# The place of the last quad's attention values in TensorE's order, where attention hands over to the expert network

**Profiler page.** The page is one execution under the profiler, slowest core; times in us unless marked ns, Lnnn a source line. Parts: engine busy times, 40 slices in busy tenths (PEclk is TensorE's granted clock), DMA queues, the critical chain, the costliest instruction groups (busy, mean ns, idle before and its releaser), DMA issues.

```text
span 429.5 us, 8259 instructions
## 1 busy us (share of the span) xinstructions
PE 317.6 (74%) x2117; PEld 236.5 (55%) x2117; DVE 261.6 (61%) x1094; ACT 202.9 (47%) x480; POOL 211.2 (49%) x287
## 2 busy tenths in 40 slices
PE   3676894988898877988757663898886698888500
PEld 2344572655564644656425332598876597887500
DVE  6585873786679676777875227266575255665242
ACT  3262453675457744567335632455543243664331
POOL 7455133773327414755356424553676636655422
PEclk9996896999999699998889957899898798988855
DMA  6701187344998627333000001211111233211131
GB/s 142 111 1 52 39 197 244 95 150 118 283 280 261 201 76 235 90 100 100 2 26 27 2 2 50 63 56 45 40 44 43 77 95 98 71 43 46 61 98 49
DMA packets 34727, 40.92 MB, mean 95 GB/s; under 512 B 4955, under 2 KB 25738, under 8 KB 34410
## 3 DMA queue, kind: packets, MB, share of 16 engines
q1 hardware_dynamic: 31970, 34.86, 28.9%
q0 software_dynamic: 2496, 5.13, 3.7%
q10 hardware_dynamic: 216, 0.41, 0.4%
HBM read 27.13 MB, written 21.98 MB: 114 GB/s over the span
## 4 chain that ended last, share of the span: by engine, by line
PE 42%; DVE 22%; issue 11%; POOL 8%; DMA 6%; ACT 5%; SPq 3%; DVEq 1%; POOLq 0%; ACTq 0%
PE X L980 8%; PE S L992 7%; PE O L829 6%; PE S L812 5%; DVE junk L1303 5%; PE X L794 5%; POOL qx L504 2%; PE M L839 2%; DVE stats_e L1256 2%; DMA probs<-x_rows 1%; POOL x_rows L602 1%; ACT probs L1162 1%; DVEq L1561 1%; DMA qx<-max_out 1%; PE M L870 1%
## 5 line engine op out<-in xcount | busy, mean ns | idle before, releaser
L1303 DVE CUSTOM_DVE_ANT_0 junk<-X,mask 128x512 f32<-128x512 f32 (+3 forms) x256 | 113.6, 486 | 53.6 <-PE X L794 53.1
L1162 ACT ACTIVATE probs<-S 128x512 f32<-128x512 f32 x160 | 90.7, 604 | 84.6 <-PE S L812 84.5
L527 POOL TENSOR_SCALAR_AFFINE_SELECT probs<-probs 128x512 f32<-128x512 f32 (+1 forms) x80 | 44.3, 560 | 112.2 <-ACT probs L1162 109.4
L812 PE MATMUL S<-qx,kx 128*128 128x512 f32 (+3 forms) x256 | 82.2, 388 | 14.1 <-DMA qx<-max_out 5.9
L794 PE MATMUL X<-kx,qx 126*128 126x512 f32 (+3 forms) x256 | 76.4, 358 | 9.1 <-DVE maxes L1303 5.5
L1205 ACT ACTIVATE probs<-X,b_cols 128x128 f32<-128x128 f32 x184 | 52.3, 368 | 54.3 <-PE X L980 54.1
L980 PE MATMUL X<-probs 128*128 128x128 f32 x368 | 56.4, 302 | 19.4 <-DVE probs L1564 14.1
L670 POOL DMA_INDIRECT y_rows<-probs,put_to x46 | 45.9, 998 | 43.2 <-DVE probs L1571 36.1
L980 PEld LDWEIGHTS X<-probs 128*128 128x128 f32 x368 | 50.6, 213 | 22.3 <-DVE probs L1564 21.5
L794 PEld LDWEIGHTS X<-kx,qx 126*128 126x128 f32 x256 | 50.6, 208 | 21.8 <-DVE maxes L1303 13.8
L812 PEld LDWEIGHTS S<-qx,kx 128*128 128x128 f32 x256 | 44.1, 201 | 33.5 <-issue 12.1
(11 more groups left out here) (231 smaller groups left out, 399.2 us busy)
## 6 DMA issues: line engine op xcount, KB each, us to landing
x_rows<-x_rows SPq DMA_DIRECT2D x17, 516.0 KB, 4.8
kx<-k_rows SPq DMA_DIRECT2D x12, 256.0 KB, 3.9
qx<-q_rows SPq DMA_DIRECT2D x48, 64.0 KB, 3.1
probs<-x_rows SPq DMA_DIRECT2D x46, 64.5 KB, 1.9
q_rows<-q_out SPq DMA_DIRECT2D x9, 256.0 KB, 3.0
k_rows<-k_out SPq DMA_DIRECT2D x9, 256.0 KB, 3.0
w1s<-in_L_ffn_w SPq DMA_DIRECT2D x2, 1024.0 KB, 8.4
w2s<-in_L_ffn_w SPq DMA_DIRECT2D x4, 512.0 KB, 10.3
```

The lines of the kernel that those rows point to most:

```text
L527: pool.affine_select(out=v, in_=v, compare_op=ALU.is_ge, fill=0.0, base=0, pattern=pattern, channel_multiplier=-1).then_inc(masked, 1)
L812: mm = pe.matmul(S[:, (NU * g + u) % 3, col:col + T - P * ch], kx[:, g % RING, ch * P:(ch + 1) * P], qx[:, g % RING, head, ch * P:T], star ...
L1162: act.activation(probs[:, g % 2, u * 512:(u + 1) * 512], S[:, (NU * g + u) % 3], ACT.Exp, scale=SCALE).then_inc(exps, 1)
L1303: dve.tensor_tensor_reduce(out=junk[:, k % 2, 0:width], in0=X[:, f % 3, col:col + width], in1=mask[:, T - width:T], scale=1.0, scalar=LOWE ...
```

**Old kernel.**

| What | Value |
|---|---|
| Median of 3 runs | 424.46 us (422.67 to 426.99) |
| The profiled execution | 431.24 us, span 429.5 us |
| PE busy | 317.6 us (74%) |
| DVE busy | 261.6 us (61%) |
| POOL busy | 211.2 us (49%) |
| ACT busy | 202.9 us (47%) |
| Share of the chain that ended last: PE / DVE / issue | 42% / 22% / 11% |
| Values (L829) busy, all 16 quads | 45.6 us |

**Reference program.**

```python
mod = (_silu(c) @ wmod).reshape(c.shape[0], 6, 1, -1)        # sa, ca, ga, sb, cb, gb
h = _layernorm(x) * (1 + ca) + sa
x = x + ga * attn(h)          # x is 4 x 512 x 128; 16 heads of 8, causal softmax(q k / sqrt(8)) v, @ Wo, layer norm
h = _layernorm(x) * (1 + cb) + sb
x = x + gb * ffn(h)

def ffn(x):                   # 8 experts, 128 -> 512 -> 128, two chosen for each token
    logits = (x @ gate_w + gate_b) / 0.9
    gate_probs = softmax(where(in_top_2(logits), logits, -inf))
    h = gelu(einsum('bsd,edf->bsef', x, w1) + b1)
    expert_out = einsum('bsef,efd->bsed', h, w2) + b2
    return layernorm(einsum('bse,bsed->bsd', gate_probs, expert_out)) * ln_g + ln_b
```

**Patch.** The matmuls of the last quad's values are issued first, and the first tile's turn and matmuls behind them. Nothing is added or removed, and no other engine's program is changed.

```diff
             pe.wait_ge(w_in, 16 * 6)
+            values_of_last()
             turn(0)
             first(0)
-            values_of_last()
             pe.wait_ge(o_out, G)
             turn(1)
             turn(2)
```

**Forecast.** The prediction took TensorE's order to bound the kernel where the change acts. A second tile 4.8 us earlier, less 0.8 us given back to the clock, made 4.0 us and so 420.5 us, range 417.5 to 424.0 us.

**Effect.** The edit saved 0.79% of the run time.

| What | Before | After |
|---|---|---|
| Median of 20 runs each | 427.0 us (422.67 to 430.05) | 423.16 us (420.7 to 426.4) |
| Ratio after / before | | 0.9921, 95% interval 0.9897 to 0.9944 |
| The profiled execution | 431.24 us, span 429.5 us | 426.4 us, span 424.5 us |
| PE / DVE / POOL / ACT busy | | 313.3 / 267.3 / 211.2 / 203.6 us |

A forecast was written before the change was run, and what follows sets the result against it.

The forecast's parts named there:

- The values can end before VectorE's copies are through, at either clock: TensorE's idle stretch before the first tile's matmuls: values end at about 264.5 us, or 266.3 at low clock, before VectorE's copies.
- The second tile's matmuls come 4.8 us earlier: TensorE's second expert tile: its matmuls start at about 269.9 us in place of 274.74, 4.8 us earlier.
- 0.8 us goes back to the clock: TensorE at the tiles: no longer warmed by the values, one set of eight matmuls runs at the low level, -0.8 us.
- What follows shifts as a whole, and GpSimd's scatters may eat a little: Last batch's side work, routing and second half of tiles shift together; GpSimd's unmoved batch 2 scatters take a little, unsized.
- The strongest way to the other side: First three tiles: low clock costs six sets times 0.8 us, 4.9 us; a later wait stays; 425.4 us, no own chance.
- The sum of 4.0 us: Whole kernel: 4.8 us gained at the second tile less 0.8 us to the clock gives 4.0 us, so 420.5 us.

**Why the prediction was right, and where it was mis-sized.**

The change made the kernel 3.4 us faster (ratio 0.9921, 0.9897 to 0.9944; by the medians 3.8 us). **The main cause is that the values' matmuls (4.1 us in the old place, 2.6 and 3.8 us in the new), and the copy of their bank behind them, moved from between the first and the second expert tile into a pause of TensorE:** counted from VectorE's copy of the first tile's turned rows, the second tile's matmuls start at +3.16 and +2.14 us in two traces of the changed kernel, and at +8.05 and +8.04 in two of the kernel before.

- *The values can end before VectorE's copies are through, at either clock.* Right. They were done 2.33 us ahead of the copy in a trace where they ran high (2.62 us), and 1.13 us ahead where they ran mostly low (3.83 us). The first tile's matmuls kept their place at +0.43 us.
- *The second tile's matmuls come 4.8 us earlier.* Right: 4.89 us in the first trace, 5.9 in the second, where the first tile's matmuls ran high too (1.13 us in place of 2.04).
- *0.8 us goes back to the clock, since the values no longer warm TensorE for the tiles.* This is the step that failed, as to size and as to being a fixed sum. In the first trace the values ran at the full clock, it fell in the 2.5 us pause behind them, and by the first output add 1.31 us of the lead were gone: the second tile's first multiplication took 2.04 us in place of 1.13, its neighbour, the first tile's second multiplication, 1.72 in place of 1.26. The forecast had priced one slow set of eight, and two were slow. In the second trace of the same kernel the clock was low during most of the values and rose behind them, and nothing was given back. The two differ by 2.3 us at the last batch's output projection (+19.85 and +17.55). In three further traces with the values moved (with eight extra matmuls in the pause, with three of GpSimd's eight scatters later, and with both) the clock also was low in the values and high at the tiles, and the projection came at +18.43, +17.31 and +17.67. The extra matmuls can't be credited with that, as without them the clock rose at the same place. Both traces of the kernel before show one and the same course: TensorE was idle for 5 us, the first tile's matmuls (2.04 us) and most of the values (4.1 us) ran at the low clock, and it was up when the second tile started. The Trainium skill, TensorE: Matmul & The Clock Gate, What's actually happening, states that the clock's rise is run-variable, with different counts of slow matmuls in the same kernel; the two traces of the changed kernel agree.
- *What follows shifts as a whole, and GpSimd's scatters may eat a little.* The little was 0.3 us in the first trace, where the lead went from 3.58 us at the first output add to 3.24 at the second. With three of the eight scatters put later beside the extra matmuls, the projection came 0.76 us earlier than with the extra matmuls alone (+17.67 against +18.43); without extra matmuls, 0.24 us earlier than in the second trace (+17.31 against +17.55). Up to the projection the whole did shift, by 3.2 and 5.5 us in the two traces, and up to the router's logits by 4.9 and 5.6 us. Behind the projection the first trace gained 1.7 us more, as it alone of the four traces of the two kernels had no matmuls at the low clock behind the next pause.
- *The strongest way to the other side, the clock low through three tiles and a later wait that keeps its place, 425.4 us.* It did not come for the changed kernel: the clock was low for at most two tiles. Something like it came when 24 of the 32 values instructions were left out of the old place instead of moved. The clock stayed low for the first tile and the second (2.05 and 1.91 us for sets that took 1.13 and 1.26), only 0.40 us of lead were left at the projection, and the kernel took 427.1 us against 427.19.

The sum of 4.0 us thus met 3.4 us. The time itself, 420.5 us, stands 2.7 us below the 423.16 us measured, and 2.5 us of that are the starting point: 424.46 us was the median of three runs of the kernel before, and 20 runs give 427.0. Of the chances the outcome fell on within 1% (0.47), not on faster by over 1% (0.48). The half microsecond between the gains is within what the measurement leaves open (2.4 to 4.4 us), so the terms can be sized only by the marks in the traces, and the mean share of executions with the clock high at the first tiles stays unknown: it was low in one and high in one of the two traces of this kernel, and high in the three of its variants. How much of the lead at the projection reaches the end was not isolated either, since from there to the end the kernel before alone differs by 3.8 us from trace to trace. The kernel with later scatters and extra matmuls shows this openly: early at the projection, and yet at 426.03 us against 427.19 for the kernel before, a ratio of 0.997 (0.9935 to 1.0005). And with the extra matmuls alone the medians give a gain of 1.4 us (425.74 against 427.19), less than the changed kernel has without them, while the ratio gives 4.5 us.

**What to carry to other kernels.**

Work that waits for nothing should stand in the order ahead of work whose wait is known to be long; check that its own last input (here the last select, 0.70 us ahead of the end of the values) comes before that wait ends. The price of matmuls on TensorE's path is not their duration: where they fill the time in which the clock comes up, leaving them out can gain nothing, and what follows the pause must be priced at both clocks. Whether filler matmuls brought a clock up can only be told beside traces without them; here it came up at the same place without. To compare traces whose executions differ by 1%, count marks from an event just ahead of the change and take two traces of each kernel before sizing a term.

**What the runs showed of the hardware that was not expected.**

- With the same program, TensorE's clock at one place in the order was low in one execution and high in another. At the copy of the first tile the first trace after had just run 2.6 us at 1.00 and fell to 0.50; the second had run at 0.66 and 0.50 and rose to 1.00. It moved the output projection by 2.3 us. In six of the eight traces the clock was at 0.50 during most of the values and at 1.00 when the second tile started; the exceptions are the first trace after and the kernel with few values, in which it stayed at 0.50 for 13 us.
- A GpSimd tensor_tensor of 1.28 us on 128x512 float32 (L564) held certain VectorE instructions until it ended. L1575, a tensor_tensor of one element for each partition with both inputs in SBUF, took 1.71 and 1.64 us for 0.15 in the two traces of the changed kernel, and 1.46 in those of the kernel before. A float32 copy of 128x512 out of SBUF took 2.01 us (with the extra matmuls) and 2.00 us (with few values) for 0.43. In each case it ended within 0.3 us of the end of GpSimd's instruction, although its record starts 0.15 to 0.44 us ahead of GpSimd's, and GpSimd's own took 1.27 to 1.29 us there, within what its four executions in the trace before took (1.27 to 1.31 us). Not every VectorE instruction is held: L1314, which has one input in PSUM and a shape of 16x128, took its usual 0.28 us at 111.15 us in the trace before, while another bias add ran from 111.04 to 112.31. The Trainium skill, GPSIMD Engine Reference, Key points, states that GpSimd shares its SBUF interfaces with VectorE, and that VectorE instructions with two SBUF inputs or in a 2-port mode contend; the numbers for L1575 agree, and those of the copy agree if it runs in such a mode, which no run here shows by itself.
